# Softmax sums of attention shared between GpSimd and VectorE, without products with ones

## The edit

In the two largest groups TensorE no longer multiplies the diagonal quad with ones. GpSimd adds the four blocks of each head's first full quad into `accp`, 512 columns of float32, in three dependent adds. VectorE starts its own sum `acc` with the second quad, adds the diagonal quad in four pieces after it has masked it, folds `acc`, adds `accp`, and splits as before. Semaphores `eGp` (GpSimd's sum is there) and `eGr` (VectorE has read it) order this, and ScalarE waits for `eGp` before it writes over the first quad's slot and for `eAc` before it writes over the diagonal one. The two products of the split sum, and ScalarE's logarithm and inverse, move to the third quad of the next head. GpSimd's loads of `oring` are issued a head at a time between the sums, and `wtmp` shrinks from two buffers to one to make room for `accp`.

```diff
 def vector_summed(g, i):
-    return g >= VSUM_G and i < g
+    return g >= VSUM_G and i >= 1
+
+def pool_summed(g, i):
+    return g >= VSUM_G and i == 0
...
-        wtmp = at("wtmp", 168, [128, 2 * 512], F32)
+        wtmp = at("wtmp", 168, [128, 512], F32)
+        accp = at("accp", 170, [128, 512], F32)
...
+                def sum_first_quad(p, h):
+                    k, n = quads_before(p, h), vector_heads_before(p, h)
+                    po = (k % 3) * 2048
+                    gpsimd.wait_ge(eEx, 2 * k + 1)
+                    if n >= 1:
+                        gpsimd.wait_ge(eGr, n)
+                    gpsimd.tensor_tensor(accp[:, :], pt[:, po:po + 512],
+                                         pt[:, po + 512:po + 1024], ALU.add)
+                    gpsimd.wait_ge(eEx, 2 * k + 2)
+                    gpsimd.drain()
+                    gpsimd.tensor_tensor(accp[:, :], accp[:, :],
+                                         pt[:, po + 1024:po + 1536], ALU.add)
+                    gpsimd.drain()
+                    gpsimd.tensor_tensor(accp[:, :], accp[:, :],
+                                         pt[:, po + 1536:po + 2048], ALU.add).then_inc(eGp, 1)
+
+                for i in range(NOS):
+                    load_output(i)
+                done = NOS
+                for p in range(2, NG):
+                    for h in range(NH):
+                        while done - NOS < 48 and output_used_at(done - NOS) < (
+                                p, h * (group_of(p) + 1)):
+                            load_output(done)
+                            done += 1
+                        sum_first_quad(p, h)
...
-                    if vector_summed(g, i):
+                    if g >= VSUM_G:
                         mm.then_inc(eQ, 1)
                         return
-                    first = i == g if g >= VSUM_G else i == 0
+                    first = i == 0
...
                 def vector_sums(p, h):
                     x = 16 * p + h
+                    tensor.wait_ge(eSc, x)
                     tensor.wait_ge(eHl, vector_heads_before(p, h) + 1)
...
-                            hilo[:, (x % 2) * 1024 + w * 512:(x % 2) * 1024 + (w + 1) * 512],
-                            start=False, stop=(w == 1))
+                            hilo[:, (x % 2) * 1024 + w * 512:(x % 2) * 1024 + (w + 1) * 512],
+                            start=(w == 0), stop=(w == 1))
...
-                            if unsummed is not None:
+                            if unsummed is not None and i == 2:
                                 vector_sums(*unsummed)
...
-                                    n = vector_read(k - 3)
+                                    n, m = vector_read(k - 3), pool_read(k - 3)
                                     if n is not None and a == 0:
                                         scalar.wait_ge(eAc, n + 1)
+                                    if m is not None and a == 0:
+                                        scalar.wait_ge(eGp, m + 1)
...
+                            late = last is not None and group_of(last // 16) >= VSUM_G
+                            if last is not None and i == (2 if late else int(g >= VSUM_G)):
                                 log_sum(last)
...
                 def add_quad(k, i):
                     po = (k % 3) * 2048
-                    if i == 0:
+                    if i == 1:
...
+                def add_diagonal(k):
+                    po = (k % 3) * 2048
+                    vector.drain()
+                    vector.tensor_tensor(acc[:, 0:512], acc[:, 0:512], pt[:, po:po + 512], ALU.add)
+                    vector.tensor_tensor(acc[:, 640:1024], acc[:, 640:1024],
+                                         pt[:, po + 512:po + 896], ALU.add)
+                    vector.drain()
+                    vector.tensor_tensor(acc[:, 256:512], acc[:, 256:512],
+                                         pt[:, po + 1024:po + 1280], ALU.add)
+                    vector.tensor_tensor(acc[:, 896:1024], acc[:, 896:1024],
+                                         pt[:, po + 1280:po + 1408], ALU.add).then_inc(eAc, 1)
...
                     vector.tensor_tensor(acc[:, 0:512], acc[:, 0:512], acc[:, 512:1024], ALU.add)
+                    vector.wait_ge(eGp, n + 1)
+                    vector.drain()
+                    vector.tensor_tensor(acc[:, 0:512], acc[:, 0:512], accp[:, :],
+                                         ALU.add).then_inc(eGr, 1)
...
-                            if vector_summed(g, i):
+                            if vector_summed(g, i) and i < g:
                                 add_quad(k, i)
...
+                                if g >= VSUM_G:
+                                    add_diagonal(k)
-                            if last is not None and i == min(g, VSUM_G):
+                            if last is not None and i == (1 if (p, h) == (2, 0) else min(g, 2)):
                                 normalise(last)
```

More of the change, by code:

```diff
@@ L99, in vector_read, with pool_read, output_used_at @@
             h, i = divmod(k, group_of(p) + 1)
-            return vector_quads_before(p, h) + i if vector_summed(group_of(p), i) else None
+            return vector_quads_before(p, h) + i - 1 if vector_summed(group_of(p), i) else None
         k -= n
+def pool_read(k):
+    for p in range(NG):
+        n = 16 * (group_of(p) + 1)
+        if k < n:
+            h, i = divmod(k, group_of(p) + 1)
+            return vector_heads_before(p, h) if pool_summed(group_of(p), i) else None
+        k -= n
+def output_used_at(j):
+    p, w = j // 16 + 1, j // 4 % 4 * 16 + 12 + j % 4
+    q = 0
+    while not fill_range(p, q)[0] <= w < fill_range(p, q)[1]:
+        q += 1
+    return p, q
 def fill_range(p, q):
@@ L338, in build_program @@
         eSc = sem("eSc"); eRc = sem("eRc"); eNo = sem("eNo")
-        eSm = sem("eSm"); eAc = sem("eAc"); eHl = sem("eHl")
+        eSm = sem("eSm"); eAc = sem("eAc"); eGp = sem("eGp"); eGr = sem("eGr"); eHl = sem("eHl")
         oC = sem("oC"); oL = [sem(f"oL{i}") for i in range(NOS)]; oW = sem("oW"); oT = sem("oT"); oV = sem("oV"); oY = sem("oY")
@@ L703, in _, with load_output @@
                     gpsimd.wait_ge(gS[i], 16 * (64 // NGO))
-                for i in range(64):
+                def load_output(i):
                     if i >= NOS:
@@ L710, in _ @@
                     ).then_inc(oL[i % NOS], 16)
+                def sum_first_quad(p, h):
[23 more added lines that the diff above has]
+                        sum_first_quad(p, h)
+                for i in range(done, 64):
+                    load_output(i)
             @block.sync
@@ L1197, in weighted_values @@
                             start=(first and c == 0),
-                            stop=(i == g and c == 3 and g < VSUM_G))
+                            stop=(i == g and c == 3))
                     mm.then_inc(eQ, 1)
@@ L1471, in _ @@
                             k += 1
-                            if last is not None and i == (1 if g >= VSUM_G else 0):
+                            late = last is not None and group_of(last // 16) >= VSUM_G
+                            if last is not None and i == (2 if late else int(g >= VSUM_G)):
                                 log_sum(last)
-                            if last is not None and i == min(1, g):
+                            if last is not None and i == (2 if late else min(1, g)):
                                 inverse_sum(last)
@@ L1909, in output @@
                     vector.wait_ge(wL[s], 32 * (i // NXW + 1))
-                    vector.tensor_tensor(
-                        wtmp[:, (i % 2) * 512:(i % 2 + 1) * 512], acc,
-                        gate_slot(s), ALU.mult).then_inc(oV, 1)
+                    vector.drain()
+                    vector.tensor_tensor(wtmp[:, :], acc, gate_slot(s), ALU.mult).then_inc(oV, 1)
                     vector.drain()
                     vector.tensor_tensor(
-                        xw[:, s * 512:(s + 1) * 512],
-                        wtmp[:, (i % 2) * 512:(i % 2 + 1) * 512],
+                        xw[:, s * 512:(s + 1) * 512], wtmp[:, :],
                         xw[:, s * 512:(s + 1) * 512], ALU.add).then_inc(oY, 1)
```

## The program it belongs to

```python
xn = _layernorm(x, axis=-1)
s = _L0_attn_ref(xn, ...)       # 16 heads of 128, 4 key heads, rope, low-rank bias
g = _silu(_L0_ffn_ref(xn, ...)) # 2048 -> 5632 -> 2048
x = x + s * g

# in _L0_attn_ref
scores = jnp.einsum('bhsd,bhtd->bhst', q, k) * scale + bias
scores = jnp.where(causal[None, None], scores, jnp.finfo(scores.dtype).min)
attn = jax.nn.softmax(scores, axis=-1)
out = jnp.einsum('bhst,bhtd->bhsd', attn, v)
return out.transpose(0, 2, 1, 3).reshape(B, S, E) @ Wo.T
```

## Where the time went without the edit

| | |
|---|---|
| time, median of 3 runs | 2721.82 us |
| the profiled execution's own time | 2721.59 us |
| its span, slowest core | 2720.1 us |
| TensorE matmul busy | 2640.8 us (97%) |
| VectorE busy | 1986.4 us (73%) |
| ScalarE busy | 900.3 us (33%) |
| GpSimd busy | 296.6 us (11%) |
| TensorE in the chain that ended last | 91% |

### Its profile

One profiled execution on the slowest core, in us unless ns is written; L12 is line 12 of the kernel. 1 busy time (PEld: TensorE's weight loads), 2 busy tenths in 40 slices (PEclk: granted clock), 3 DMA queues, 4 the chain that ended last, 5 costly groups with the idle time before them and its releaser, 6 DMA issues.

```text
span 2720.1 us, 39043 instructions; the slowest of 8 cores (2714.6 to 2720.1 us)
## 1 busy us (share of the span) xinstructions
PE 2640.8 (97%) x12665; PEld 1195.7 (44%) x12920; DVE 1986.4 (73%) x2431; ACT 900.3 (33%) x1143; POOL 296.6 (11%) x558
## 2 busy tenths in 40 slices
PE   5999999999999999999999999999999899999998
PEld 3444444444444444444444444444444344443443
DVE  6588886677777776778877777776777135787884
ACT  3455551222222221010222222220010865666770
POOL 0000000111111102221000000012221000000000
PEclk9999999999999999999999999999999999999999
DMA  8966766799999836463754544535458548444237
GB/s 249 229 109 101 109 101 114 108 134 131 132 140 132 124 63 197 139 184 113 127 91 81 93 86 85 94 87 166 136 159 210 156 132 242 122 125 129 84 100 218
DMA packets 154549, 362.49 MB, mean 133 GB/s; under 512 B 24944, under 2 KB 70128, under 8 KB 151792
## 3 DMA queue, kind: packets, MB, share of 16 engines
q0 software_dynamic: 66208, 242.26, 48.0%
q1 hardware_dynamic: 88144, 117.71, 14.8%
HBM read 453.22 MB, written 77.60 MB: 195 GB/s over the span
## 4 chain that ended last, share of the span: by engine, by line
PE 91%; DMA 2%; issue 2%; DVE 2%; ACT 2%; DVEq 1%; ACTq 0%; SPq 0%; POOL 0%; POOLq 0%
PE f_ps L1088 38%; PE d_ps L1044 19%; PE u_ps L1003 13%; PE w_ps L1220 5%; PE sc L1135 4%; PE o_ps L1178 3%; PE fin L1220 2%; PE vps L944 2%; PE sm_ps L1195 1%; ACT pt L1466 1%; PE sc L1118 1%; DMA xt<-x 1%; PE sc L1125 1%; PE u_sum L966 1%; PE sm_ps L1205 1%
## 5 line engine op out<-in xcount | busy, mean ns | idle before, releaser
L1088 PE MATMUL f_ps<-xs,w 128*128 128x512 bf16 x2073 | 481.7, 379 | 2.7 <-DVE w L1583 0.6
L1003 PE MATMUL u_ps<-xn,ring 128*128 128x512 bf16 x1628 | 368.4, 379 | 2.2 <-issue 0.5
L1466 ACT ACTIVATE pt<-sc,st_bneg 128x1024 bf16<-128x1024 f32 (+1 forms) x320 | 298.0, 982 | 168.6 <-PE sc L1135 82.9
L1088 PE MATMUL f_ps<-xs,ring 128*128 128x512 bf16 x1379 | 329.9, 379 | 6.1 <-DVE rout L1660 2.7
L1088 PE MATMUL f_ps<-xn,w 128*128 128x512 bf16 x1378 | 316.2, 379 | 1.6
L1088 PEld LDWEIGHTS f_ps<-xs,w 128*128 128x128 bf16 x2112 | 206.6, 98 | 250.1 <-issue 1.1
L1003 PEld LDWEIGHTS u_ps<-xn,ring 128*128 128x128 bf16 x1664 | 161.2, 98 | 196.2 <-issue 4.5
L1044 PE MATMUL d_ps<-bring,aring 128*128 128x512 bf16 x1036 | 227.8, 379 | 2.7 <-DVE bring L1777 1.6
L1088 PEld LDWEIGHTS f_ps<-xs,ring 128*128 128x128 bf16 x1408 | 137.6, 98 | 171.4 <-issue 5.9
L1088 PEld LDWEIGHTS f_ps<-xn,w 128*128 128x128 bf16 x1408 | 137.8, 98 | 166.1
L1220 PE MATMUL w_ps<-oring,ob 128*128 128x512 bf16 x754 | 184.9, 379 | 1.3 <-DVE ob L1903 0.6
(11 more groups left out here) (166 smaller groups left out, 3368.3 us busy)
## 6 DMA issues: line engine op xcount, KB each, us to landing
ring<-wg POOLq DMA_DIRECT2D x88, 512.0 KB, 8.4
ring<-wu POOLq DMA_DIRECT2D x88, 512.0 KB, 8.4
bstr<-wd_b POOLq DMA_DIRECT2D x176, 256.0 KB, 5.0
oring<-sp_o POOLq DMA_DIRECT2D x64, 512.0 KB, 6.1
wd_b<-wd POOLq DMA_DIRECT2D x44, 512.0 KB, 11.6
xt<-x SPq DMA_DIRECT2D x16, 1024.0 KB, 8.1
xw<-x SPq DMA_DIRECT2D x64, 256.0 KB, 4.7
y<-xw SPq DMA_DIRECT2D x64, 256.0 KB, 4.4
```

The lines of the kernel that those rows point to most:

```text
L1003: mm = tensor.matmul(ups[:, po + q * 512:po + (q + 1) * 512], ring_ap(pc, ec * 128, 128), xn[:, ec * S + hh * 1024 + q * 512: ec * S + hh ...
L1088: mm = tensor.matmul(fps[:, bank * 512:(bank + 1) * 512], product_weights(n, k, ec), product_tokens(k, ec), start=(ec == 0), stop=(ec == 7))
L1466: scalar.activation(pt[:, (k % 3) * 2048 + a * 1024: (k % 3) * 2048 + a * 1024 + n], sc[:, a * 1024 + lo:a * 1024 + lo + n], AF.Exp, bias= ...
```

## Measured

Change in run time: +1.7%.

The changed kernel takes 2767.94 us (median), against 2721.31 us for the kernel before in the same set of runs: a ratio of 1.0173, 95% interval 1.0161 to 1.0185, so some 47 us slower. The profiled execution's slowest core has a span of 2765.8 us.

The account below looks back on a forecast made before the run. VectorE was taken to become the limit: 9.7 + 3.1 = 12.8 us a head, 13.7 with gaps, against 11.31 in the last group; 24 to 38 and 15 to 29 us more, about 50, gave 2772. Predicted: 2765 us, 2706 to 2805.

Parts of the forecast that it names:

- the 17.3 us of products: TensorE's diagonal-quad products with ones, last two groups: 0.54 us a head, 17.3 us over 32 heads, given back if nothing else limits.
- the opposite case: Last two groups: GpSimd and VectorE do not hold each other up, the loop fits, TensorE stays the limit: 2708 us.
- the mechanism: Last two groups: GpSimd's and VectorE's adds, nearly all with both inputs in SBUF, hold each other up; chance 0.65.
- that term: GpSimd's three dependent 512-column adds a head: 2.1 to 4.1 us, say 3.1, added to VectorE's 9.7 us.
- the heads' lengths: Time a head before the change, TensorE setting the end: 10.81 us with three quads, 11.31 us with four.
- The last head: In the opposite case, some 3 us at the last head come off the 17.3 us saved.

## Looking back

### Why the prediction was right

The forecast was 2765 us (2706 to 2805), slower by 2% or less, and 2767.94 us were measured. Its argument: the 17.3 us of products that TensorE loses do not count, since GpSimd's and VectorE's adds hold each other up and VectorE becomes the limit. The range also holds the 2708 us of the opposite case, so that lying in it says little; the mechanism and the terms of the sum say more.

**The mechanism was right, and it is the main cause.** In the changed kernel GpSimd's adds make VectorE's two-input adds of 1024 columns last 1813 and 1585 ns instead of 1226, and the subtraction 1444 instead of 692. VectorE is busy 363.06 us in the two groups; with GpSimd's adds cut to 8 columns, and the same program on VectorE, 299.08. The difference is 64.0 us, or 2.0 us for each of 32 heads. Taking it away brought the kernel from 2767.94 to 2744.34 us; with the output step moved ahead of the diagonal adds as well, taking it away is worth 2769.91 - 2726.18 = 43.7 us. With memsets in place of the adds, GpSimd is busy about as long without reading, VectorE's two-input adds keep 1226 ns, and the kernel takes 2747.27 us. So it is the reading. (That GpSimd's time plays no part was tried with the diagonal adds ahead of the output step only.)

The Trainium skill (SBUF — State Buffer, Who interferes with whom) says that a VectorE instruction with two SBUF inputs contends with a GpSimd instruction that reads SBUF and not with one that only writes it. This case's runs agree on both: 1813 and 1585 ns against adds, 1226 ns against memsets.

**The size of that term.** GpSimd's three adds were put at 2.1 to 4.1 us, say 3.1. Undisturbed, one takes 1.15 us, 3.45 for three; as they ran, behind VectorE, 1.37 + 1.40 + 1.84 = 4.6 us. The hold-up of VectorE was taken as the whole 3.1 us and is 2.0, while GpSimd's own adds became 1.2 us longer: the two engines share the loss. That the rest of GpSimd's time falls into VectorE's gaps and one-input work is likely and was not measured. The Trainium skill (GPSIMD Engine Reference, Performance versus the Vector engine) gives 4497 ns for an add of 2048 columns; a quarter of it, 1.12 us as an estimate, is close to the measured 1.15.

**A step that failed: the heads' lengths.** They were put at 10.81 and 11.31 us, from stretches that did not begin where the groups begin; they were 10.6 and 12.6. In group 3 VectorE was busy 10.3 us a head, not 9.48, so both the work and the room were misjudged. For group 2, 15 to 29 us more were forecast, and for group 3, 24 to 38; 18.1 and 29.4 were measured. With the bounds put right the same sum gives 15 to 30 and 16 to 30. That the sum fits is in part luck. In group 3 VectorE was forecast to be busy 12.8 us a head and was busy 12.9, but the 12.8 were made of too little work and too much hold-up; and the next three points were not in the sum.

**Not foreseen: the order of VectorE's work is a second cause.** The diagonal's four adds take 2.0 us and stand ahead of the output step, whose first multiplication frees the bank for TensorE's next product. Even with GpSimd's adds cut to 8 columns and VectorE's adds at their old length, TensorE waited 24.3 us for it, and the kernel took 2744.34 us. With the output step first as well it took 2726.18. Thus the order is worth 18 us once VectorE is not held up. With GpSimd's full adds it was worth nothing (2769.91 us): TensorE then waited 36.1 us for the split sum instead. The other side that the prediction named, 2708 us if the engines did not hold each other up, would not have come true in this order: without the hold-up the kernel still took 2744.34 us.

**Not foreseen: the first head of group 2.** In the changed kernel GpSimd's second add there starts 12.42 us after the first has ended, and TensorE then waits once for ScalarE, which waits for GpSimd: 5.5 us on the profiled core, 1.7 to 6.8 us over the eight. GpSimd's part of the change alone, with the diagonal on TensorE, took 2736.24 us with no other large wait than this one, 8.4 us on the profiled core. What holds the second add back is very likely the drain ahead of it, which waits for loads; the last section shows the lines.

**Not foreseen: TensorE's clock.** The stage became 47.5 us longer. TensorE's waits in it rose from 7.8 to 58.3 us, by 50.5; 17.3 us of work were saved, by the forecast's own figure; this leaves 14.3 us. The granted clock over the two groups was 1.00 before and 0.98 after, which over 418 us is about 8 us, an estimate. Some 6 us are not put down to anything.

**The last head** was right: TensorE waits 5.9 us for the split sum instead of 2.6, and "some 3 us" had been said.

Left open: whether the diagonal on VectorE pays without GpSimd when the output step comes first. VectorE alone in the changed order took 2744.65 us; the other order was not tried. The smaller parts of the change (one `wtmp` buffer instead of two, the later products of the split sum, GpSimd's loads between its sums) were not tried one by one. With all of them in, 8-column adds on GpSimd and the output step first, the kernel took 2726.18 us, so they are not what costs the 47 us.

### What to carry to other kernels

Before work is moved to GpSimd, look at what VectorE does at the same time: adds with two SBUF inputs on both engines shut each other out in this kernel (1226 ns became 1813), and handing a quad over made it 23 us slower than letting VectorE add it (2767.94 against 2744.65 us). Work that is added to an engine also delays what stands behind it in its program, so look for the step there that frees another engine's buffer (worth 18 us here); when the engine is full, though, moving that step only moved the wait. And find the bounds of a stage by its first instruction in the timeline before dividing by the number of heads.

### What the runs showed of the hardware

GpSimd's `drain`, which the program puts between dependent adds, very likely waits for the loads that GpSimd has issued before it. In the changed kernel, GpSimd's lines of the timeline (start, us, what it waited for):

```profile
2287.33 0.53 POOL L732 DMA_DIRECT2D oring<-sp_o  x1 [0.29 <-issue]
2289.07 1.14 POOL L743 TENSOR_TENSOR accp<-pt 128x512 f32<-128x512 bf16 x1 [1.21 <-ACT pt L1523]
2302.63 1.15 POOL L747 TENSOR_TENSOR accp<-accp,pt 128x512 f32<-128x512 f32 x1 [12.42 <-issue]
...
2344.03 1.38 POOL L743 TENSOR_TENSOR accp<-pt 128x512 f32<-128x512 bf16 x1 [4.06 <-DVE acc L1958]
2347.00 1.29 POOL L747 TENSOR_TENSOR accp<-accp,pt 128x512 f32<-128x512 f32 x1 [1.59 <-issue]
```

The first add, with no drain ahead of it, starts as soon as its input is there; the second, behind a drain, starts 12.42 us after the first has ended, and the view shows nothing that it waits for. Loads had been issued up to 2287.86, and the DMA share was 0.97 between 2286 and 2304 us. Three things in the traces speak for the loads.

- Of the 32 heads, eight have loads issued just ahead of their first add. In these the second add starts 0.48 us or more after the first has ended; in none of the other 24 does the view show such idle time.
- In six of the eight the last load lands after the first add has ended. In five of these the second add starts about 0.3 us after that landing: in the head at 2344.03 the last load was issued at 2339.44 and took 7.3 us to land, and the second add starts at 2347.00.
- With GpSimd's adds cut to 8 columns, a memset and a drain stand ahead of the first add of group 2's first head, and no wait for a semaphore between them. There it is the first add that is late:

```profile
2305.57 0.19 POOL L746 TENSOR_TENSOR accp<-pt 128x8 f32<-128x8 bf16 x1 [16.14 <-issue]
```

The sixth is the first head: there the second add starts 3.8 us after the last landing, not 0.3 (issued at 2287.33, landed 11.5 us later, second add at 2302.63). Why is open, and no run leaves the drain out.

TensorE came out of that first head's wait of 5.52 us at half its clock. Busy time by stretch, changed kernel (PEclk is the third number from the end):

```profile
2306.00:2312.00 6.00, 5.57 (x15) 1.66 (x16) 3.16 (x3) 3.53 (x4) 3.72 (x3) 0.50 0.95 217
2312.00:2318.00 6.00, 6.00 (x32) 2.12 (x31) 3.14 (x8) 2.68 (x5) 0.00 (x0) 1.00 0.06 21
```

0.50, or 1.2 GHz, from 2306 to 2312 us, and 1.00, or 2.4 GHz, from 2312 on. Two more of its waits, of 2.2 us each, ended at 2454.97 and 2671.56 us, and PEclk was 0.66 between 2455 and 2460 and 0.50 between 2672 and 2676.
